# Two transformer layers on eight cores: GpSimd's running sum waits for the shift, and a second chunk of the expert product goes in three rounded passes

## The edit

GpSimd makes the low half of the next w1 first and then adds the product, and in groups 3 to 13 it waits before the sum for the group's shift (shift_ready). Chunk 2 joins chunk 3 in SPLIT_EARLY: VectorE casts and subtracts two blocks of w2 and makes the halves of two hidden chunks, that of chunk 2 ahead of the clip, that of chunk 3 behind it; TensorE takes chunk 2 in three passes; the last expert stays plain. The halves have four buffers, not three.

```diff
-SPLIT_EARLY = (3,)
+SPLIT_EARLY = (2, 3)
-HSLOTS = 3
+HSLOTS = 4
@@ gpsimd
             for s in range(E + 1):
+                if s + 1 < E:
+                    low_w1(s + 1)
                 if s >= 3:
                     if s == 3:
                         pool.wait_ge(prod_full, 1)
                     else:
                         pool.wait_ge(acc_done, s - 3)
                     pool.wait_ge(prod_full, s - 1)
+                    if 0 <= s - FIRST_SLOT + 1 < UNITS0:
+                        pool.wait_ge(shift_ready, s - FIRST_SLOT + 2)
                     g.tensor_tensor(acc[:, :], acc[:, :], prod[:, (s - 2) % 2, :], ALU.add).then_inc(acc_done, 1)
-                if s + 1 < E:
-                    low_w1(s + 1)
@@ vector
                 if s:
                     split_w2(s - 1)
+                    split_hidden(s - 1, 2)
                 if 0 <= u < UNITS0:
                     clip(u)
                 if s:
-                    for f in SPLIT_EARLY:
-                        split_hidden(s - 1, f)
+                    split_hidden(s - 1, 3)
```

## What the kernel has to compute

```python
# D = 128, E = 16 experts, F = 512, TOP_K = 4; xn: layer norm of x
logits = -dist2(xn, keys) + xn @ rw.T + rb
topv, topi = top_k(logits, 4);  w = softmax(topv)
hidden = gelu(einsum('bld,efd->blef', xn, w1) + b1)
exp_out = einsum('blef,edf->bled', hidden, w2) + b2
fused = sum(w[..., None] * take(exp_out, topi), axis=2)
x = x + attention(xn) + fused
```

## The kernel as it stood

| what | before |
|---|---|
| time, median of 3 runs | 217.01 us (215.83 to 217.1) |
| time of the profiled execution | 216.07 us |
| span of its slowest core | 214.3 us |
| busy: PE / DVE / ACT / POOL | 94% / 70% / 57% / 20% |
| gated products of neighbouring groups start at (timeline) | 72.85, 81.05, 89.38 us |
| a plain chunk: its start to the next work on TensorE (timeline) | 83.61 to 84.56 us |
| a chunk in three passes, likewise | 80.01 to 80.79 us |
| VectorE, halves of a hidden chunk, alone: cast, subtraction, next operation start at | 30.95, 31.40, 32.01 us |
| VectorE, two casts of 128x128 one behind the other start at | 30.48 and, for the weights of the attention, 29.48, 29.61 us |
| VectorE, two subtractions of 128x128 one behind the other start at | 30.07, 30.28 us |
| VectorE, cast of w2 in the group of 81.05 starts at | 81.71 us |

### Its profile

How to read it: one execution, slowest core, us unless ns; L and a number is a source line. 1 busy time by engine, 2 the same in 40 slices (tenths; PEclk the granted TensorE clock), 3 DMA queues, 4 the chain that set the end, 5 groups by cost and what they waited for, 6 DMA issues and landing times.

```text
span 214.3 us, 3556 instructions; the slowest of 8 cores (208.5 to 214.3 us)
## 1 busy us (share of the span) xinstructions
PE 202.3 (94%) x1295; PEld 130.1 (61%) x1295; DVE 150.8 (70%) x374; ACT 123.0 (57%) x192; POOL 43.1 (20%) x53
## 2 busy tenths in 40 slices
PE   8679999989999999999999999999999899889994
PEld 8546868665666665656755655655648876543333
DVE  1736695559889888798798796685638687784604
ACT  2023665539779779779788788693610270553370
POOL 8020202202422422332242243233010000000000
PEclk9965999999999999999999999999999999999999
DMA  5798029302303713112523033010000000000000
GB/s 120 121 337 302 4 98 349 98 0 102 92 6 101 254 40 102 29 69 89 223 85 101 0 98 102 0 50 3 0 0 0 0 3 0 0 0 3 0 0 24
DMA packets 7204, 16.10 MB, mean 75 GB/s; under 512 B 899, under 2 KB 1924, under 8 KB 6676
## 3 DMA queue, kind: packets, MB, share of 16 engines
q1 hardware_dynamic: 6724, 15.28, 21.8%
q10 hardware_dynamic: 464, 0.61, 1.7%
HBM read 15.72 MB, written 0.16 MB: 74 GB/s over the span
## 4 chain that ended last, share of the span: by engine, by line
PE 88%; DVE 6%; issue 3%; DMA 2%; ACT 0%; DVEq 0%
PE ps L1068 21%; PE ps L1044 8%; PE ps L1046 7%; PE ps L1045 7%; PE ps L1135 3%; PE ps L1294 3%; PE ps L1331 3%; PE ps L1346 3%; PE ps L1171 2%; PE ps L1063 2%; PE ps L1156 2%; PE ps L1296 2%; DMA x_in<-in_x 2%; PE ps L1132 2%; PE ps L1065 2%
## 5 line engine op out<-in xcount | busy, mean ns | idle before, releaser
L475 ACT ACTIVATE hid_f<-ps,cols 128x512 f32<-128x512 f32 x64 | 42.2, 678 | 31.5 <-PE ps L1046 31.4
L1068 PE MATMUL ps<-hid_f,w_f 128*128 128x512 f32 x98 | 51.4, 610 | 0.6 <-issue 0.5
L1044 PE MATMUL ps<-xh_t,w_l 128*128 128x512 f32 x64 | 39.9, 623 | 0.0
L410 POOL TENSOR_TENSOR w_l<-w_f,w_h 128x512 fp32r<-128x512 f32 x16 | 20.4, 1276 | 66.7 <-ACT w_h L430 66.7
L464 ACT ACT_TABLE_LOAD x26 | 33.4, 1283 | 0.5
L423 POOL TENSOR_TENSOR acc<-acc,prod 128x512 f32<-128x512 f32 x14 | 17.8, 1270 | 46.1 <-DVE prod L679 46.1
L1046 PE MATMUL ps<-xl_t,w_h 128*128 128x512 f32 x64 | 25.8, 403 | 0.0
L1045 PE MATMUL ps<-xh_t,w_h 128*128 128x512 f32 x64 | 25.7, 402 | 0.0
L1068 PEld LDWEIGHTS ps<-hid_f,w_f 128*128 128x128 f32 x98 | 17.0, 188 | 5.6 <-issue 2.5
L932 DVE TENSOR_REDUCE mx<-ps 128x1 f32<-128x512 f32 (+1 forms) x24 | 15.9, 687 | 6.2 <-PE ps L1296 5.9
L1044 PEld LDWEIGHTS ps<-xh_t,w_l 128*128 128x128 f32 x64 | 12.3, 193 | 10.3 <-issue 8.8
(11 more groups left out here) (248 smaller groups left out, 335.1 us busy)
## 6 DMA issues: line engine op xcount, KB each, us to landing
w_f<-in_w SPq DMA_DIRECT2D x32, 256.0 KB, 2.9
gate_b<-gates_scratch SPq DMA_DIRECT2D x4, 1024.0 KB, 8.1
cb<-in_c_b SPq DMA_DIRECT2D x1, 744.0 KB, 10.1
wts<-in_wts SPq DMA_DIRECT2D x1, 672.0 KB
turns<-in_c_rope SPq DMA_DIRECT2D x1, 512.0 KB, 10.4
x_in<-in_x SPq DMA_DIRECT2D x1, 256.0 KB, 3.9
wt_loc<-in_wt_loc ACTq DMA_DIRECT2D x1, 256.0 KB, 5.6
wt_cls<-in_wt_cls SPq DMA_DIRECT2D x1, 256.0 KB, 9.9
```

The costliest lines, as they stand in the source:

```text
L410: g.tensor_tensor(w1_l[:, e % 2, :], w1_f[:, e % WBUF, :], w1_h[:, e % 2, :].bitcast(F32), ALU.subtract).then_inc(w1_ready, 1)
L475: ins = nc.scalar.activation(hid_f[:, u % RING, :], bank(H_BANK + u % 2), ACT.Gelu, bias=b1[:, u:u + 1])
L1044: mm(dst, w1_l[:, s % 2, fs], xh_t[:, :], start=True, stop=False)
L1068: mm(bank(Y_BANK), w2_f[:, s % WBUF, f * P:(f + 1) * P], hid_f[:, u % RING, :], start=f == 0, stop=f == FC - 1).then_inc(chunk_done, 1)
```

## Timing with the edit

Run time went up by 5.9%.

| | before | after |
|---|---|---|
| time, median | 216.97 us | 230.19 us |
| ratio, with its 95% interval | | 1.059 (1.056 to 1.062) |
| span of the profiled core | 214.3 us | 227.7 us |
| busy: PE / DVE / ACT / POOL | 94 / 70 / 57 / 20% | 89 / 74 / 55 / 19% |
| gated product of group 3 starts at | 48.11 us | 49.47 us |

The kernel is 5.9% slower. The ratios leave out executions in which the cores of one die showed a lower granted clock and a longer time (here one of the four after, 245.46 us), while the medians include them. From the gated product of group 4 to that of group 13 the trace has 74.61 us before (56.33 to 130.94) and 86.61 after (57.97 to 144.58): 12.0 us more, 1.33 in each of nine groups. Group 3 adds 0.28 us, and groups 13 to 15 together give back 0.27.

A forecast was written before the change was run, and what follows sets the result against it. The prediction took TensorE and VectorE as level, so VectorE's delays lengthen an attention group. About 1.4 us in 9 full groups, 12.6 us, less 0.17 in a few groups outside: 217 plus 12, 229 us, range 215 to 232.

The forecast's parts named there:

- TensorE and VectorE were level: In an attention group, time VectorE gains or loses between gated product and transpose of the shifts shortens or lengthens the group.
- VectorE's net work: On VectorE in a group: 1.4 us added by cast, subtraction and hidden halves, 1.1 back from w2; net 0.3 us more.
- The casts: VectorE's casts of w2, after the gated product: if GpSimd's later sum holds a cast, 0.3 us more.
- The scaling product: VectorE, line 811: reached about 0.5 us later, it would wait behind GpSimd's subtraction for w1, about 1 us.
- The three terms as stated: Per group: VectorE's net 0.3 us, a held cast 0.3 us, the scaling product's wait about 1 us.
- The gain on TensorE: A chunk's plain product becomes three rounded passes on TensorE, 0.95 to 0.78 us: 0.17 us saved, 2.6 us in 15 groups.
- The fallback prices: Kernel time without the scaling product's collision but with casts held, 221 us; with neither held, some 219 us.

## Looking back

### Why the prediction was right

**The main cause.** In nine attention groups (4 to 12) VectorE's scaling product, 0.21 us of work, waits behind GpSimd's subtraction for the next w1 and lasts 1.10 us. The row maximum and the shift come behind it on VectorE, TensorE waits for the shift, and the group grows from 8.27 us to 9.61 (means of groups 4 to 11). With GpSimd's subtraction merely made to wait for the scaling product, and all else as changed, a group took 8.72 us and the kernel 220.8 us, where the changed kernel had 230.2. So 0.89 us of a group's 1.35 comes from this one meeting; over the nine groups it is 7.7 us of 12.0. What else the profiled executions of these two kernels differ by, 1.3 us, stands ahead of group 3.

**TensorE and VectorE were level.** The prediction started from the transpose of the shifts, which in the kernel before began at 88.17 us, 0.06 after VectorE had written them:

```profile
87.94 0.17 DVE L785 TENSOR_TENSOR nm<-mx,nm 96x8 f32<-96x8 f32 x1
```

From this it took that time lost on VectorE lengthens the group and time gained shortens it. The first half held: with 0.17 us taken from TensorE's chunk and more than that added to VectorE, TensorE waited 9.8 us ahead of this transpose in all, and the share of VectorE in the chain that ended last went from 6% to 38%. The second half didn't. With GpSimd's new order and wait alone, without the new chunk, VectorE's subtraction of w2 fell from 1.39 to 0.29 us, and the time stayed the same (216.4 us against 216.4): VectorE waited 0.53 us for ScalarE's exp, and the weighting behind the clip began 3.51 us after the gated product in both kernels, when TensorE had finished its plain chunk.

**VectorE's net work.** Forecast was 0.3 us a group: 1.4 added for the chunk's halves, 1.1 given back by w2's subtraction, which no longer waits for GpSimd's sum. With GpSimd's two operations moved so that they hold neither the casts nor the scaling product a group took 8.49 us, 0.23 over the 8.27 before. The 1.1 us given back are worth something only beside the new chunk: the new chunk without GpSimd's wait took 234.4 us, more than the 230.2 of both.

**The casts.** Forecast was 0.3 us a group if GpSimd's moved sum held them; the pair took 0.59 us where it takes 0.35 alone. When, beside the freed scaling product, the sum was started 0.84 us earlier against the gated product, the kernel fell from 220.8 to 218.4 us, 0.23 us a group.

**The scaling product.** It was forecast to come about 0.5 us later, so that it falls behind a subtraction that it had missed by 0.03 us, and to wait about 1 us. It came 0.4 us later, counted from the gated product, and was held 0.89. The Trainium skill, "SBUF — State Buffer", section "SBUF: two separate sides", says that VectorE and GpSimd share a pair of ports as an exclusive lock, so that whoever starts first keeps it for its whole instruction and the other is blocked, also when a VectorE operation with two inputs in SBUF meets a GpSimd operation that reads SBUF. The trace agrees: the product ended 0.06 us after GpSimd's end.

The margin of 0.03 us was that of one group; over groups 3 to 12 of the kernel before it was 0.00 to 0.20 us. It is as narrow after the change: in groups 3, 13 and 14, where the casts kept their 0.35 us, the product started 0.09, 0.08 and 0.22 us ahead of the subtraction and wasn't held; group 3 grew by only 0.28 us, and 13 and 14 became shorter. So the held casts may be what carries the product behind the subtraction in the other nine. Whether freeing the casts alone would have freed the product too isn't shown, as no run did that.

**The sum.** The three terms as stated, 0.3, 0.3 and 1 us, make 1.6 a group, not the 1.4 that the prediction went on with; measured they are 0.23, 0.23 and 0.89, that is 1.35, and each was a little too large. Nine groups give 12.0 us in the trace, against 12.6 forecast. That the 12 us of the forecast are what the groups took is in part luck: each term was too large, and the slip in adding them took about as much away; by the terms as stated it would have been some 14. The gain on TensorE appears where VectorE has room: groups 13 and 14 are 0.18 and 0.16 us shorter, as the 0.17 us a chunk had it, and without the new chunk they were 8.45 and 7.43 us, as before; group 15 is 0.07 longer. The fallback prices were right too: 221 us with the casts held but not the scaling product (220.8 measured) and 219 with neither held (218.4).

**What it didn't have.** The medians differ by 13.2 us, the groups by 12.0. In the profiled execution the remainder stands ahead of group 3, whose gated product starts at 49.47 us, not 48.11. Of these 1.36 us 1.17 had passed before VectorE's first cast of w2 (31.65 against 30.48), ahead of the first work that the change touches. Three other kernels with the same work up to there had the gated product at 48.15, 48.34 and 49.42 us, and the eight cores at 43.54 to 49.47 in the kernel after and 41.98 to 48.11 in the kernel before. So most of it isn't put down to the change. Which core's start-up is late in which execution stays open.

### What to carry to other kernels

Before moving work to VectorE beside a busy GpSimd, lay the two timelines over each other and look at the margins: an operation with two inputs in SBUF that misses a GpSimd operation by 0.03 us, as the scaling product did, is safe only until something ahead of it grows. A held operation shows as a long busy record, not as idle time, so compare the duration of one form over the trace (0.21 against 1.10 us). And a wait that keeps two operations apart gains only if the one set free is on the path that sets the end: GpSimd's wait for the shift alone gained nothing, while the one that freed the scaling product took 7.7 us out of nine groups.

### What the runs showed of the hardware

Not everything on VectorE is held by GpSimd. The gated product and the shift's addition, each with one tile read from PSUM and one from SBUF, kept 0.75 and 0.36 us under GpSimd's sum. A cast from SBUF to SBUF (0.46 us, 0.22 alone) was held to the end of that sum, and a product with both inputs in SBUF (1.10 us, 0.21 alone) to the end of GpSimd's subtraction. The hold goes both ways: GpSimd's subtraction lasted 1.58 us, not 1.28, when it started 0.24 us into a VectorE subtraction of 0.69 us.
